# A recommender head whose pair of tables is fetched first and packed in four pieces

**Profiler page.** The page is one execution under the profiler, slowest core; times in us unless marked ns, Lnnn a source line. Parts: engine busy times, 40 slices in busy tenths (PEclk is TensorE's granted clock), DMA queues, the critical chain, the costliest instruction groups (busy, mean ns, idle before and its releaser), DMA issues.

```text
span 103.8 us, 1401 instructions
## 1 busy us (share of the span) xinstructions
PE 72.4 (70%) x455; PEld 65.2 (63%) x455; DVE 79.0 (76%) x184; ACT 53.8 (52%) x130; POOL 58.3 (56%) x69
## 2 busy tenths in 40 slices
PE   0000697031883299999999999789799988996342
PEld 0000492020652299999799999679599987995331
DVE  3699999999999969999999991005899469594490
ACT  0563510699789994999999986210630017000000
POOL 3377777877777877777777777777874000000000
PEclk9999999999999556999999999999999999999955
DMA  2999999999999999961111111111111000000000
GB/s 62 340 328 409 379 439 372 443 395 388 359 442 429 399 347 388 456 257 33 25 25 28 32 28 33 25 25 25 25 25 25 6 0 0 0 0 9 3 3 3
DMA packets 5249, 18.21 MB, mean 175 GB/s; under 512 B 1543, under 2 KB 3655, under 8 KB 4727
## 3 DMA queue, kind: packets, MB, share of 16 engines
q1 hardware_dynamic: 2183, 15.12, 37.2%
q0 software_dynamic: 1888, 1.94, 8.1%
q10 hardware_dynamic: 1168, 1.03, 3.0%
HBM read 18.08 MB, written 0.01 MB: 174 GB/s over the span
## 4 chain that ended last, share of the span: by engine, by line
PE 48%; ACT 18%; DMA 17%; issue 8%; DVE 5%; DVEq 1%; ACTq 0%
PE ps_s L660 20%; DMA rows<-in_tables 12%; ACT packed L491 7%; ACT hot L478 6%; PE ps_sel L634 5%; DMA rows<-in_w_top 5%; PE ps_s L725 5%; PE ps_sel L708 5%; PE ps_a L708 3%; PE ps_turn L708 3%; ACT diags L484 2%; PE ps_near L654 2%; DVE picked L1068 1%; PE ps_turn L625 1%; PE ps_sel L706 1%
## 5 line engine op out<-in xcount | busy, mean ns | idle before, releaser
L439 POOL DMA_INDIRECT got<-in_tables,flat x43 | 41.6, 967 | 13.1 <-issue 13.1
L660 PE MATMUL ps_s<-packed,diags 128*128 128x196 f32 x128 | 26.3, 358 | 1.8 <-issue 1.8
L660 PEld LDWEIGHTS ps_s<-packed,diags 128*128 128x128 f32 x128 | 23.9, 204 | 2.0 <-issue 1.9
L484 ACT ACTIVATE diags<-ident,w_scale 128x128 f32<-128x128 f32 x64 | 19.9, 405 | 0.0
L434 POOL DMA_INDIRECT got_e<-in_tables,flat_e x16 | 15.8, 987 | 7.3 <-issue 4.6
L478 ACT ACTIVATE hot<-ps_near,full_sb 128x512 f32<-128x512 f32 x16 | 9.9, 684 | 13.7 <-PE ps_near L654 13.7
L491 ACT ACTIVATE packed<-rows 128x3136 f32<-128x3136 f32 x4 | 12.2, 3054 | 5.6 <-DMA rows<-in_tables 5.5
L1036 DVE TENSOR_TENSOR rows<-rows,ps_w 128x3136 f32<-128x3136 f32 x4 | 13.6, 3414 | 0.9 <-DMA rows<-in_tables 0.9
L596 PE MATMUL ps_a<-spread_in,ones 128*128 128x128 f32 x6 | 2.4, 497 | 14.2 <-DVE spread_in L848 11.1
L1068 DVE TENSOR_REDUCE picked<-ps_sel 128x4 f32<-128x392 f32 x8 | 4.4, 564 | 9.8 <-PE ps_sel L708 9.8
L596 PEld LDWEIGHTS ps_a<-spread_in,ones 128*128 128x128 f32 x6 | 1.5, 312 | 15.3 <-issue 11.1
(11 more groups left out here) (187 smaller groups left out, 122.0 us busy)
## 6 DMA issues: line engine op xcount, KB each, us to landing
rows<-in_tables SPq DMA_DIRECT2D x4, 3136.0 KB, 12.5
half_sb<-half_const SPq DMA_DIRECT2D x1, 936.0 KB, 17.4
rows<-in_w_top SPq DMA_DIRECT2D x1, 896.0 KB, 9.1
rows<-in_w_top ACTq DMA_DIRECT2D x1, 768.0 KB, 5.4
got<-in_tables,flat POOLq DMA_INDIRECT x43, 2.4
got_e<-in_tables,flat_e POOLq DMA_INDIRECT x16, 9.0
full_sb<-full_const ACTq DMA_DIRECT2D x1, 235.0 KB, 6.9
idx<-in_sparse SPq DMA_DIRECT2D x1, 208.0 KB, 2.6
```

What stands on the lines that cost most here:

```text
L439: pool.indirect_dma_start(got[:, b, s, :], None, table_rows, bass.IndirectOffsetOnAxis(ap=flat[:, b, s:s + 1], axis=0)).then_inc(landed, 16)
L484: act.activation(diags[:, d % DIAGS, :], ident[:, :], ACT.Copy, scale=w_scale[:, d:d + 1]).then_inc(diag_made, 1)
L660: pe.matmul(ps_pair, diags[:, d % DIAGS, :], packed[:, d // 2, :, d % 2], start=d == 0, stop=d == D - 1).then_inc(diag_used, 1)
```

**Timings so far.**

| what | value |
|---|---|
| median of 3 runs | 105.15 us (104.78 to 105.61) |
| the profiled execution's own time, and its span | 105.97 us, 103.8 us |
| TensorE, weight loads | 72.4 us (70%), 65.2 us (63%) |
| VectorE | 79.0 us (76%) |
| ScalarE | 53.8 us (52%) |
| GpSimd | 58.3 us (56%) |
| transfers | 18.21 MB, 347 to 456 GB/s in the slices from 10 to 44 us |
| mean granted TensorE clock | 0.943 |

**Task.**

```python
emb = jax.vmap(lambda tab, idx: tab[idx], in_axes=(0, 1))(tables, sparse)   # 26 tables of 12500 x 64
sparse_vec = jnp.transpose(emb, (1, 0, 2)).reshape(B, 26 * 64)              # B = 2048
dense_vec = dense @ W_bot + b_bot                                           # 13 -> 64
top = jnp.concatenate([sparse_vec, dense_vec], axis=1) @ W_top + b_top      # 1728 -> 256
out = sigmoid(jnp.mean(top, axis=1))
```

**Modification.** The pair's rows are fetched right behind the indices, in four transfers with a semaphore each, and w_top and the constants move to ScalarE's queue. W_top's blocks lie in the buffer of the one-hot rows instead of `rows[1]`. ScalarE packs the first piece between its sums of w_top. The features of the items are turned earlier, and ScalarE sends them with four small transfers into blocks, so that one product of 512 columns takes the place of four of 128 in `nearness`. The lines are gone: VectorE multiplies and reduces both single tables whole, and the order in which tables are chosen becomes 3, 0, 2, 18. The features are computed behind the keys on VectorE, and the loop over extra rounds is written once in place of six times.

```diff
-SCORED = PAIR + BY_VEC
+SCORED = (BY_VEC[0],) + PAIR + (BY_VEC[1],)
...
-    near = np.zeros((P, J, P), np.float64)
+    near = np.zeros((P, P), np.float64)
     far = np.zeros((P, J, C), np.float64)
     c = np.arange(C)
+    for n in range(4):
+        near[32 * n], near[32 * n + 1], near[32 * n + 2] = 2 * q, -256, -1
...
-        wt_sb = rows[1][:, :, :].rearrange("p c d -> p (c d)")[:, 0:TP * NTOP].rearrange("p (c n) -> p c n", c=TP)
...
+        wt_sb = hot[:, :, :, :].rearrange("p n j q -> p (n j q)")[:, 0:TP * NTOP].rearrange("p (c n) -> p c n", c=TP)
...
-                for span in SPANS:
-                    made = eng.snap(extra // (2 * span) * (2 * span), min_val=0, max_val=MAX_ROUNDS)
-                    with eng.If(made + span <= extra):
-                        with eng.Fori(0, span) as one:
-                            one_round(eng.snap(made + one + 1, min_val=1, max_val=MAX_ROUNDS))
+                with eng.Fori(0, MAX_ROUNDS - 1 - STATIC) as one:
+                    with eng.If(one < extra):
+                        one_round(eng.snap(one + 1, min_val=1, max_val=MAX_ROUNDS))
...
-            blocks = w_top[0:T * D, :].rearrange("(c q) n -> q c n", q=P)
-            sp.dma_start(wt_sb[:, 0:W_FIRST, :], blocks[:, 0:W_FIRST, :]).then_inc(w_first_in, 16)
-            sp.dma_start(wd_sb[:, :], w_top[T * D:T * D + D, :]).then_inc(small_in, 16)
-            sp.dma_start(dense_sb[:, :, :], dense.rearrange("(p j) f -> p j f", p=P)).then_inc(small_in, 16)
-            sp.dma_start(last_rows[:, :], tables[:, LAST, :]).then_inc(small_in, 16)
-
-            def pair_half(k):
+
+            def pair_rows(k, piece):
                 beside = (PAIR[1] - PAIR[0]) * VOCAB * D
-                sp.dma_start(rows[k][:, :, :].rearrange("p c d -> p (c d)"),
-                             bass.AP(tables.tensor, PAIR[0] * VOCAB * D + k * C * D,
-                                     [[C2 * D, P // 2], [beside, 2], [1, C * D]])).then_inc(pair_in[k], 16)
+                of = slice(piece * CP, (piece + 1) * CP)
+                sp.dma_start(rows[k][:, of, :].rearrange("p c d -> p (c d)"),
+                             bass.AP(tables.tensor, PAIR[0] * VOCAB * D + (k * C + piece * CP) * D,
+                                     [[C2 * D, P // 2], [beside, 2], [1, CP * D]])).then_inc(pair_in[2 * k + piece], 16)
 
             def whole(k, t):
                 sp.dma_start(rows[k][:, :, :].rearrange("p c d -> p (c d)"),
                              bass.AP(tables.tensor, t * VOCAB * D, [[C * D, P], [1, C * D]])).then_inc(vec_in[k], 16)
 
-            sp.wait_ge(w_rest_in, 16)
-            pair_half(0)
-
-            sp.wait_ge(wsum_ready, 1 + TP - W_VEC)
-            pair_half(1)
-            sp.dma_start(half_sb[:, :].bitcast(U16), half_dram[:, :]).then_inc(half_in, 16)
+            pair_rows(0, 0)
+            pair_rows(0, 1)
+            sp.dma_start(dense_sb[:, :, :], dense.rearrange("(p j) f -> p j f", p=P)).then_inc(small_in, 16)
+            sp.dma_start(last_rows[:, :], tables[:, LAST, :]).then_inc(small_in, 16)
+            pair_rows(1, 0)
+            pair_rows(1, 1)
+            sp.dma_start(half_sb[:, P:].bitcast(U16), half_dram[:, P:]).then_inc(half_in, 16)
             sp.wait_ge(packed_ready, PIECES)
             whole(0, BY_VEC[0])
...
+            act.dma_start(full_sb[:, :], full_dram[:, :]).then_inc(full_in, 16)
             act.dma_start(wt_sb[:, W_FIRST:TP, :], blocks[:, W_FIRST:TP, :]).then_inc(w_rest_in, 16)
+            act.dma_start(wt_sb[:, 0:W_FIRST, :], blocks[:, 0:W_FIRST, :]).then_inc(w_first_in, 16)
+            act.dma_start(near.bitcast(U16), half_dram[:, 0:P]).then_inc(near_in, 16)
+            act.dma_start(wd_sb[:, :], w_top[T * D:T * D + D, :]).then_inc(small_in, 16)
             act.dma_start(wbot_sb[:, 0:NF], w_bot_t).then_inc(small_in, 16)
             act.dma_start(wbot_sb[:, NF:DC], b_bot.rearrange("(d o) -> d o", o=1)).then_inc(small_in, 16)
-            act.dma_start(full_sb[:, :], full_dram[:, :]).then_inc(full_in, 16)
             act.dma_start(btop_sb[:, :], b_top.rearrange("(d n) -> d n", d=D)).then_inc(small_in, 16)
...
+            pack(0, 0)
             act.wait_ge(w_first_in, 16)
             for c in range(W_VEC, W_FIRST):
                 sum_block(c)
+            act.wait_ge(features_turned, 1)
+            act.activation(features_t[:, :, :], ps_feat, ACT.Copy).then_inc(features_t_ready, 1)
+            act.wait_ge(features_t_ready, 1)
+            for n in range(4):
+                act.dma_start(blocks_of[32 * n:32 * n + 3, :, :], features_t[0:3 * J, n, :]).then_inc(blocks_in, 16)
...
-            pack(0, 0)
+            pack(0, 1)
             act.wait_ge(w_wide, 1)
             act.activation(w_scale[:, :], ps_wide[0], ACT.Copy).then_inc(w_scale_ready, 1)
             for k in range(QUADS):
                 own = slice(k * TPAD, (k + 1) * TPAD)
                 act.activation(w_diag[own, k, :], ps_wrows[own, :], ACT.Copy).then_inc(w_diag_ready, 1)
-
-            pack(0, 1)
             act.wait_ge(w_scale_ready, 1)
-            copy_turned(0)
             for d in range(4):
                 make_diag(d)
+            copy_turned(0)
             copy_turned(1)
             keep_weights(0)
             pack(1, 0)
             copy_turned(2)
             keep_weights(1)
             pack(1, 1)
+            for d in range(4, 10):
+                make_diag(d)
             keep_weights(2)
...
+            pe.wait_ge(features_ready, 1)
+            for t in range(4):
+                mm = pe.transpose(ps_feat[:, t, :], features[:, t, :, :, :], ident_h[:, :])
+            mm.then_inc(features_turned, 1)
...
-                for j in range(4 * k, 4 * k + 4):
-                    mm = pe.matmul(ps_near[k % 2][:, j - 4 * k, :], near[:, j, :], features_t[:, n, :], start=True, stop=True)
-                mm.then_inc(near_ready, 1)
+                pe.matmul(ps_near[k % 2][:, :, :], near[32 * n:32 * n + 3, :],
+                          blocks_of[32 * n:32 * n + 3, 4 * k:4 * k + 4, :], start=True, stop=True).then_inc(near_ready, 1)
...
             dots_of_pair(0, 8)
-            pe.wait_ge(half_in, 16)
-            pe.wait_ge(features_ready, 1)
-            for t in range(4):
-                mm = pe.transpose(ps_feat[:, t, :], features[:, t, :, :, :], ident_h)
-            mm.then_inc(features_turned, 1)
-            dots_of_pair(8, 16)
-            pe.wait_ge(features_t_ready, 1)
+            pe.wait_ge(near_in, 16)
+            pe.wait_ge(blocks_in, 16 * 4)
             nearness(0, 0)
             nearness(0, 1)
-            dots_of_pair(16, 20)
+            dots_of_pair(8, 12)
             nearness(0, 2)
             nearness(0, 3)
-            dots_of_pair(20, 24)
+            dots_of_pair(12, 16)
...
+            pe.wait_ge(half_in, 16)
+            choose(0)
             pe.wait_ge(halves_ready, 2)
             pe.matmul(ps_moved[0], same, pair_scores[:, 0, 0:C], start=True, stop=False)
             pe.matmul(ps_moved[0], lower, pair_scores[:, 0, C:C2], start=False, stop=True).then_inc(moved, 1)
             pe.matmul(ps_moved[1], upper, pair_scores[:, 1, 0:C], start=True, stop=False)
             pe.matmul(ps_moved[1], same, pair_scores[:, 1, C:C2], start=False, stop=True).then_inc(moved, 1)
-            choose(0)
             for k in range(4):
                 nearness(2, k)
-
-
-            pe.wait_ge(scores_ready[1], 1)
-            pe.wait_ge(weighed, 1)
-            for g in range(D // LINE):
-                mm = pe.matmul(ps_lines, ident[:, :], rows[1][:, CP:C, g * LINE:(g + 1) * LINE], start=g == 0,
-                               stop=g == D // LINE - 1)
-            mm.then_inc(lines_ready, 1)
             choose(1)
             for k in range(4):
                 nearness(3, k)
+
             choose(2)
...
-            def weigh(k, piece):
+            def score(k, piece):
 
                 of = slice(piece * CP, (piece + 1) * CP)
-                return v.tensor_tensor(rows[k][:, of, :], rows[k][:, of, :],
-                                       ps_wide[1 + k][:, None, :].broadcast_to([P, CP, D]), ALU.mult)
-
-            def score(k, piece):
-
-                of = slice(piece * CP, (piece + 1) * CP)
-                weigh(k, piece).then_inc(vec, step.up())
+                v.tensor_tensor(rows[k][:, of, :], rows[k][:, of, :], ps_wide[1 + k][:, None, :].broadcast_to([P, CP, D]),
+                                ALU.mult).then_inc(vec, step.up())
                 v.wait_ge(vec, step.n)
-                v.tensor_reduce(scores[:, 2 + k, of], rows[k][:, of, :], AX.X, ALU.add).then_inc(scores_ready[2 + k], 1)
+                v.tensor_reduce(scores[:, 3 * k, of], rows[k][:, of, :], AX.X, ALU.add).then_inc(scores_ready[3 * k], 1)
...
             v.wait_ge(vec_in[1], 16)
-            weigh(1, 1).then_inc(weighed, 1)
             score(1, 0)
+            add_up(0)
             read_chosen(0)
-            add_up(0)
+            score(1, 1)
             add_up(1)
```

(98 more changed lines are left out.)

**Outcome.** The kernel now needs 12.9% more time.

The changed kernel takes 118.94 us, the median of 4 runs (118.11 to 120.5), against 105.05 us before: a ratio of 1.129, 95% interval 1.120 to 1.137. The profiled execution took 120.5 us, at the upper end of its runs, with a span of 118.7 us.

The account below looks back on a forecast made before the run. Bound by ScalarE up to the pair's dots, then VectorE and TensorE in turn; 1.7 (up to the dots) + 1.2 (after them) + 0.3 (loop), about 3.2 us saved, gives 102.0 us, range 98.8 to 105.8.

Parts of the forecast that it names:

- the path up to the dots: ScalarE's work before the pair's dots: pair packed from about 11 us, last packing done at 34.8 instead of about 36.1.
- the way to the other side: Pair's transfers starve w_top: landing near 20, dots near 39, time about 107 us; slower by over 1% given 0.16.
- the price of the new order on ScalarE: Before the dots: first piece packed by 14.5, four small transfers about 0.6 us each, still 1.2 to 1.5 us won.
- wider products: At the dots: wide near products, with the transposes moved away, give another 0.3 us.
- the part after the dots: From the dots' end to the kernel's end: about 35.7 us, against 36.9 before.
- dropping the lines: After the dots: sums in lines, 5.36 us on the chain, go; VectorE reduces one piece more, 3.42 us.
- the new order of choosing: VectorE after the first choice: 6.8 us of multiply and reduce replace a stretch with 7.76 us idle before choosing.
- the loop over extra rounds: VectorE's 2.79 us of issue when the single loop is skipped: may shorten, 0.3 us counted.

**Why the prediction was wrong.**

It forecast 102.0 us, faster; the kernel took 118.94 us, slower by 13.9. "The pair" below are the two tables whose scores TensorE makes, and "the dots" are its products for them, which wait for ScalarE to pack the pair's rows and for weights made of the sums of w_top.

**The main cause: the pair's transfers starve w_top.** Before, the pair was held until one part of w_top had landed, and the other part was ahead of it in the same queue. Changed, four transfers of the pair, in pieces of 12.25 KB, one for each partition, run from SyncE's queue while w_top waits in ScalarE's, cut into 1,664 pieces of 1 KB. W_top landed at 24.4 and 30.1 us instead of 6.2 and 10.3, VectorE stood 18.8 us before it, and the dots of the pair started at 54.35 instead of 36.21. With w_top read in 256 pieces of 6 and 7 KB, the same bytes in the same order, it landed at 6.9 and 13.3, and the kernel took 104.58 us: the whole loss gone. With the pair held behind w_top it took 108.23 us. With the order of the fetch alone put into the old kernel, that one became 6.3 us slower (111.78 in one run).

**The step that failed** is the path up to the dots: fetched first, the pair was to be packed from about 11 us and done at 34.8, with w_top in as early as before. W_top's landing at 10.31 was taken from a trace in which the pair had been held back, and the sum had no term for what the two queues do to each other. W_top landed at 30.1, and the fourth packing ended at 54.2. The starving of w_top was named as the way to the other side, at 107 us, but sized too small: it was put at a landing near 20 and dots from 39. The forecast range ended at 105.8 and so left out even that case. The old trace had a hint, though not of the size: small gathers issued before 24 us, beside the large transfers, took 9.0 us to land, and those issued later 2.4 (medians).

**A second step failed too: the price of the new order on ScalarE.** The prediction let ScalarE pack the first piece by 14.5, before its last sums of w_top, issue four small transfers at about 0.6 us each, and still win 1.2 to 1.5 us at the start of the dots. The run with w_top in wide pieces is nearest to what it supposed: the pair was fetched first, w_top landed at 6.9 and 13.3, and the first packing ended at 15.0. Yet the four transfers took 3.6 us, not 2.4, the weights' columns behind them came at 20.5 instead of 12.8, the last packing ended at 38.5 instead of the forecast 34.8, and the dots started at 38.56. The order itself was tried with the pair held: ScalarE waited 7.0 us for the pair's rows with three sums of w_top undone, and the columns came at 24.9; with that packing moved behind the columns they came at 16.5, and the kernel went from 108.23 to 102.27 us. Even then the dots started at 36.91, no sooner than the 36.21 of before: the 1.2 to 1.5 us forecast there showed in no run. Nor can the 0.3 us forecast from wider products be told from the spread: from their start to their end the dots took 30.1 to 31.4 us in the runs with the wider products, and 30.6 to 31.4 in those without.

**Right in kind, too small: the part after the dots.** The forecast was 1.2 us from dropping the lines (sums of one table's half on TensorE) and from the new order of choosing, and 0.3 us from the loop over extra rounds; this part became 3.7 us shorter (33.2 against 36.95), and it took 33.0 in every other run of the changed kernel. The mis-sized term is the loop: written once in the old kernel, it made that 2.1 us faster, since the way past the body that is not taken fell from 2.79 to 0.54 us, and the part after the dots took 34.5 us there. What is left for lines and order, 34.5 less 33.0 to 33.2, is about 1.3 to 1.5 us, near the 1.2 forecast. It was lost to view behind the late start.

That the kernel with the pair held and its first packing moved took 102.27 us, close to the forecast 102.0, bears nothing out: it was 0.7 us later at the start of the dots, where 1.2 to 1.5 had been counted as won, and the part behind them gave more than twice what was counted.

**Not the main cause: ScalarE's blocked issuing.** It issued until 24.5 us, one small transfer taking 13.1; but with those issues moved to SyncE the kernel still took 117.17 us in one run, as w_top itself landed at 19.3 and 29.1.

**What to carry to other kernels.**

A transfer that everything waits for, when it is cut into small pieces, can lose its landing time to a large one beside it: 10.3 us became 30.1 here. Before moving a large fetch forward, ask which small-piece transfer on another queue it will run against, and either hold it until that one has landed or make the pieces wide. An engine that has a sum to finish for others should not stand in program order before rows that land later: here that order cost 6.0 us with the pair held. A loop that is nearly never taken is worth a short body, 2.1 us here.

**What the runs showed of the hardware that was not expected.**

- Two queues with work did not share by bytes: beside 12.25 KB pieces, 768 KB in 1 KB pieces took 23.2 us to land, and 5.7 us in 6 KB pieces. Without the large pieces beside them the same 1 KB pieces landed in 5.3 us.
- Issuing blocked the engine that issues. With 1,792 pieces put into its queue before (128 of constants, 1,664 of w_top), ScalarE's issue of a 32 KB transfer took 13.11 us; with 384 ahead it took 0.45, and with the same 1,792 ahead but the pair held it took 0.61. So the count alone does not block; it took a queue that did not drain.
- Passing by a loop body that is not taken cost VectorE 2.79 us with six copies of the body and 0.54 with one. Why it does is not shown by these runs.
